# One rotated image of the key rows instead of two, and another order of the start-up transfers, in an attention and expert layer

### What is the reference?

```python
rel = arange(t)[None, :] - arange(t)[:, None]
rel_pos = clip(rel + 64, 0, 127)
p2c_pos = clip(-rel + 64, 0, 127)
scores = einsum('bhqd,bhkd->bhqk', Q, K) * scale
c2p = take_along_axis(einsum('bhqd,shd->bhqs', Q, pos_key) * scale, rel_pos)
p2c = take_along_axis(einsum('bhkd,shd->bhks', K, pos_query) * scale, p2c_pos).swapaxes(-1, -2)
probs = softmax(scores + c2p + p2c)
ctx = einsum('bhqk,bhkd->bhqd', probs, V)
```

### What was edited?

The image of the keys is kept once, its columns rotated by 64 (keys 64 to 511, then 0 to 63), so that the first segment and the head of the second are one run of 512 columns. The other 384 columns of the second segment are made in SBUF by VectorE, `fill_keys`, once for a group of four heads: the first segment's columns times a number for each partition plus another (0 or 1 both, by the kind of row). The k parts are written to one image, and a stack takes two DMAs and not three. TensorE writes the k projection in two pieces in rotated order; a `memset` of 32 x 64 clears part of the end rows, and TensorE waits for `k_whole` before each pair of heads.

At the start the constant rows are expanded on all 128 partitions and written by one DMA an image, 2 KB a partition, and not from 16 partitions with 1 KB rows; SyncE waits for them after the q parts and not before; two of the six gap clears go ahead of the k parts and the others right behind them, without a wait for the second stack; x of batches 1 to 7 is loaded by ScalarE's queue behind the gaps; the small loads move from the first stacks to slot 4 and the 910 KB pad load to the end of the attention; a `memset` of `winp` is dropped.

```diff
-K_END_ROWS = 30, 31, 38
+K_END_ROWS = (30, 31, 38), (39, 46, 47)
...
-        qk_img = dram("qk_rows", [3, 2 * H, HROWS, T], BF16).ap()
+        qk_img = dram("qk_rows", [2, 2 * H, HROWS, T], BF16).ap()
...
-        fixed_sb = sb("fixed_sb", [2 * D, 3])
+        fixed_sb = sb("fixed_sb", [P, 8])
...
-        k_rows = sb("k_rows", [P, RPAIRS, 2, KW], BF16)
+        k_rows = sb("k_rows", [P, RPAIRS, 2 * KW], BF16)
...
-        N_STACK = 3
-        N_PARTS = 9 + 6
+        N_STACK = 2
+        N_PARTS = 6 + 6
...
-            for img in (1, 2):
-                dst = bass.AP(qk_img.tensor, img * IMG + j * T, [[ROW_STEP * T, P], [step * T, count], [1, T]])
-                eng.dma_start(dst, part[i][:, 1, :].unsqueeze(1).to_broadcast([P, count, T])).then_inc(parts_out, 16)
+            dst = bass.AP(qk_img.tensor, IMG + j * T, [[ROW_STEP * T, P], [step * T, count], [1, T]])
+            eng.dma_start(dst, part[i][:, 1, :].unsqueeze(1).to_broadcast([P, count, T])).then_inc(parts_out, 16)
...
-            dst = bass.AP(qk_img.tensor, IMG + K_END_ROWS[i] * T, [[IMG, 2], [HROWS * T, 2 * H], [1, T]])
+            first, second = K_END_ROWS[0][i], K_END_ROWS[1][i]
+            dst = bass.AP(qk_img.tensor, IMG + first * T, [[(second - first) * T, 2], [HROWS * T, 2 * H], [1, T]])
...
-            sp.wait_ge(img_fixed, 16 * 6)
             for i in range(3):
                 sp.wait_ge(first_parts, i + 1)
                 write_q_parts(sp, i)
+            sp.wait_ge(img_fixed, 16 * 2)
             sp.wait_ge(tab_out, 16 * 6)
-            sp.wait_ge(tab_zeroed, 16 * 4)
+            sp.wait_ge(tab_zeroed, 16 * 2)
...
-                for b in range(1, B):
-                    sp.dma_start(x_all[:, b * NB:(b + 1) * NB, :], x[b].rearrange("(n p) c -> p n c", p=P)).then_inc(xall_in, 16)
...
-                sp.dma_start(slots_dram[E * REGION:SLOTS_DRAM, :].rearrange("(a b) w -> a (b w)", a=P),
-                             pads[E * TR:PADS * P, :].rearrange("(a b) w -> a (b w)", a=P)).then_inc(dummies_out, 16)
...
-                else:
-                    sp.wait_ge(zero_set, 2)
...
-                sp.dma_start(q_rows[:, g0:g0 + 2, :], qk_img[0, h0:h0 + QG].rearrange("(g a) r t -> (a r) g t", a=2)).then_inc(done, 16)
-                for seg in range(2):
-                    k0 = SPAN * (1 - seg)
-                    sp.dma_start(k_rows[:, g0:g0 + 2, seg, :],
-                                 qk_img[2 - seg, h0:h0 + QG, :, k0:k0 + KW].rearrange("(g a) r t -> (a r) g t", a=2)).then_inc(done, 16)
+                for dst, img in ((q_rows, 0), (k_rows, 1)):
+                    sp.dma_start(dst[:, g0:g0 + 2, 0:T], qk_img[img, h0:h0 + QG].rearrange("(g a) r t -> (a r) g t", a=2)).then_inc(done, 16)
...
+                if u == 4:
                     later_loads()
...
+            sp.dma_start(slots_dram[E * REGION:SLOTS_DRAM, :].rearrange("(a b) w -> a (b w)", a=P),
+                         pads[E * TR:PADS * P, :].rearrange("(a b) w -> a (b w)", a=P)).then_inc(dummies_out, 16)
...
-                mm(o, w_in[:, k, :], hT[:, :]).then_inc(aux_ps, 1)
+                if k == 0:
+                    mm(o, w_in[:, 0, :], hT[:, :]).then_inc(aux_ps, 1)
+                else:
+                    mm(o[:, 0:KW], w_in[:, 1, :], hT[:, SPAN:T])
+                    mm(o[:, KW:T], w_in[:, 1, :], hT[:, 0:SPAN]).then_inc(aux_ps, 1)
...
-                            off = (t - 1) * P if t > 0 else KW - SPAN
-                            left = k_rows[lo:hi, k % RPAIRS, :, :].rearrange("p s t -> p (s t)")[:, off:off + P]
+                            off = ((t - 1) % NB) * P
+                            left = k_rows[lo:hi, k % RPAIRS, off:off + P]
...
+                pe.wait_ge(k_whole, heads[0] // QG + 1)
...
-                            mm(ps[:, bank, 0:cut], q, k_rows[lo:hi, k % RPAIRS, 1, 0:cut], True, False)
+                            mm(ps[:, bank, 0:cut], q, k_rows[lo:hi, k % RPAIRS, KW:KW + cut], True, False)
...
-                            mm(ps[:, bank, cut:T], q, k_rows[lo:hi, k % RPAIRS, 0, cut - SPAN:KW], False, False)
+                            mm(ps[:, bank, cut:T], q, k_rows[lo:hi, k % RPAIRS, cut - SPAN:KW], False, False)
...
-            for i in range(3):
-                act.activation(q_rows[0:2 * D, i, :], fixed_sb[:, i:i + 1].to_broadcast([2 * D, T]), ACT.Copy).then_inc(rows_fixed, 1)
+            for c0, t0, t1 in ((0, 0, T), (2, 0, KW), (4, KW, T)):
+                i = min(c0, 2)
+                act.activation(q_rows[:, i:i + 2, t0:t1], fixed_sb[:, c0:c0 + 2].unsqueeze(2).to_broadcast([P, 2, t1 - t0]),
+                               ACT.Copy).then_inc(rows_fixed, 1)
...
             act.wait_ge(rows_fixed, 4)
-            for j in range(2):
-                for i in range(3):
-                    dst = bass.AP(qk_img.tensor, i * IMG + (NP + j) * T, [[ROW_STEP * T, D], [HROWS * T, H], [1, T]])
-                    act.dma_start(dst, q_rows[D * j:D * (j + 1), i:i + 1, :].to_broadcast([D, H, T])).then_inc(img_fixed, 16)
-                for k in range(2):
-                    dst = bass.AP(tab_img.tensor, k * H * HROWS * P + (NP + j) * P, [[ROW_STEP * P, D], [HROWS * P, H], [1, P]])
-                    act.dma_start(dst, q_rows[D * j:D * (j + 1), 3:4, 0:P].to_broadcast([D, H, P])).then_inc(tab_zeroed, 16)
-            act.wait_ge(img_fixed, 16 * 6)
+            for k in range(2):
+                dst = bass.AP(qk_img.tensor, k * IMG + NP * T, [[ROW_STEP * T, P], [1, 2 * T]])
+                act.dma_start(dst, q_rows[:, 2 * k:2 * k + 2, :].rearrange("p j t -> p (j t)")).then_inc(img_fixed, 16)
+                dst = bass.AP(tab_img.tensor, k * H * HROWS * P + NP * P, [[ROW_STEP * P, P], [1, 2 * P]])
+                act.dma_start(dst, q_rows[:, 4, 0:2 * P]).then_inc(tab_zeroed, 16)
+            act.wait_ge(zero_set, 1)
+            clear_gaps(0)
+            clear_gaps(1)
             for i in range(2):
                 act.wait_ge(first_parts, 4 + i)
                 write_k_parts(act, i)
             act.wait_ge(qk_parts, 1)
             write_k_parts(act, 2)
-            act.wait_ge(zero_set, 1)
-            clear_gaps(0)
-            clear_gaps(1)
-            act.wait_ge(stacked[1], stack_count(1))
             for s in range(2, SK):
                 clear_gaps(s)
             act.dma_start(bass.AP(skew_dram, SK * 8 * P * WIN, [[1, P]]), winc[0:1, 0:P]).then_inc(gaps_zeroed, 16)
+            for b in range(1, B):
+                act.dma_start(x_all[:, b * NB:(b + 1) * NB, :], x[b].rearrange("(n p) c -> p n c", p=P)).then_inc(xall_in, 16)
...
-            pool.memset(winp[:, :, :, :], 0.0)
...
+                dve.wait_ge(aux_read, read_count("ends", n))
+                dve.memset(e_f[6 * H:P, KW:T], 0.0).then_inc(e_cut, 1)
...
+            def fill_keys(g):
+                g0 = 2 * (g % RING)
+                dve.wait_ge(stacked[g % RING], stack_count(g))
+                dve.tensor_scalar(k_rows[:, g0:g0 + 2, T:2 * KW], k_rows[:, g0:g0 + 2, 0:2 * KW - T],
+                                  fixed_sb[:, 6:7], fixed_sb[:, 7:8], ALU.mult, ALU.add).then_inc(k_whole, 1)
...
+                        if u % QG == 0 and 0 <= u // QG + 1 < NG:
+                            fill_keys(u // QG + 1)
```

More of the change, by code:

```diff
@@ L219, in adaln_layer @@
         rowsb = sb("rowsb", [P, 5, C])
-        bn2 = sb("bn2", [P, NB, 6])
+        bn2 = bn_all
         mv2 = sb("mv2", [P, NB, 2])
@@ L294, in adaln_layer @@
         x_in_ld, xn_done = sem("x_in_ld"), sem("xn_done")
-        split, qk_parts, e_parts, parts_out = sem("split"), sem("qk_parts"), sem("e_parts"), sem("parts_out")
+        e_cut, qk_parts, e_parts, parts_out, k_whole = sem("e_cut"), sem("qk_parts"), sem("e_parts"), sem("parts_out"), sem("k_whole")
         stacked = [sem(f"stacked{i}") for i in range(RING)]
@@ L625, in step_cols @@
                 c0 = NB * H
[L626 to L629, removed]
+                for t in range(NB):
+                    k0 = ((t - 1) % NB) * P
+                    last = mm(o[:, c0 + t * H:c0 + (t + 1) * H], qk[:, 1, k0:k0 + P], step_vec[:, 1, :])
                 last.then_inc(aux_ps, 1)
@@ L843, in _ @@
             for u in range(-H, NH + 3):
-                if u == 0:
+                if u == H:
                     pe.wait_ge(loads, 16 * LOADS)
@@ L1152, in split_ends @@
             def split_ends(n):
-                pool.wait_ge(aux_read, read_count("ends", n))
+                pool.wait_ge(e_cut, n + 1)
                 for i in range(3):
@@ L1220, in _ @@
             dve.memset(eps_sb[:, :], EPS).then_inc(consts, 1)
-            dve.memset(q_rows[:, 3, :], 0.0).then_inc(rows_fixed, 1)
+            dve.memset(q_rows[:, 4, :], 0.0).then_inc(rows_fixed, 1)
             links = [0]
@@ L1491, in _ @@
                 for side in range(2):
-                    dve.tensor_scalar(ends[:, k, side, 0:H], own_sb[:, :], end[k][side], scale, ALU.mult, ALU.mult)
+                    if (k, side) == (1, 1):
```

(13 more changed lines are left out.)

### What did one profiled run look like?

The page is one execution under the profiler, slowest core; times in us unless marked ns, Lnnn a source line. Parts: engine busy times, 40 slices in busy tenths (PEclk is TensorE's granted clock), DMA queues, the critical chain, the costliest instruction groups (busy, mean ns, idle before and its releaser), DMA issues.

```text
span 1189.1 us, 25687 instructions
## 1 busy us (share of the span) xinstructions
PE 1028.8 (87%) x8503; PEld 740.8 (62%) x8503; DVE 730.5 (61%) x2098; ACT 732.3 (62%) x1317; POOL 606.0 (51%) x569
## 2 busy tenths in 40 slices
PE   4129899989989997998999899989898988999995
PEld 3016565756656565665656566666565557999985
DVE  6257567758767775876786587668665464333332
ACT  2016677777778677778777777878797512333332
POOL 3148345655954775495478549646333220444441
PEclk9999899999999999999899899989999999999998
DMA  5979999998999899999989999999994251666656
GB/s 113 266 246 311 298 324 324 299 319 289 320 311 341 269 330 301 321 305 312 329 277 330 300 351 287 317 313 306 313 293 150 86 152 63 203 203 203 202 178 226
DMA packets 335430, 317.45 MB, mean 267 GB/s; under 512 B 22163, under 2 KB 307412, under 8 KB 335156
## 3 DMA queue, kind: packets, MB, share of 16 engines
q1 hardware_dynamic: 321202, 300.39, 79.7%
q0 software_dynamic: 4544, 9.38, 2.2%
q10 hardware_dynamic: 9554, 6.04, 2.1%
HBM read 206.98 MB, written 110.75 MB: 267 GB/s over the span
## 4 chain that ended last, share of the span: by engine, by line
PE 48%; DMA 19%; SPq 12%; DVE 11%; issue 6%; ACT 2%; ACTq 1%; POOL 1%; DVEq 0%; POOLq 0%
PE ps L580 31%; DMA winc<-skewed 9%; PE ps L702 9%; DMA skewed<-stage 5%; PE ps L583 5%; DVE score L1326 3%; SPq L350 3%; DVE stage L1315 3%; SPq L359 2%; SPq L344 2%; SPq L355 1%; PE ps L722 1%; SPq L440 1%; DMA skewed<-winc 1%; DMA pT<-expert_rows 1%
## 5 line engine op out<-in xcount | busy, mean ns | idle before, releaser
L1135 POOL TENSOR_TENSOR mask_t<-mask_sb,D_sb 128x512 f32<-128x512 f32 x256 | 263.1, 1049 | 344.3 <-DVE stage L1315 322.2
L1326 DVE CUSTOM_DVE_ANT_0 score<-ps,winc 128x512 f32<-128x512 f32 x512 | 331.3, 686 | 118.3 <-PE ps L583 97.4
L998 ACT ACTIVATE score<-score,low 128x512 f32<-128x512 f32 x512 | 342.6, 723 | 61.4 <-DVE low L1326 60.2
L992 ACT ACTIVATE pT<-ps 128x512 f32<-128x512 f32 x512 | 279.3, 596 | 138.0 <-PE ps L702 136.4
L702 PE MATMUL ps<-id_sb,score 128*128 128x128 f32 x2048 | 279.4, 281 | 10.1 <-ACT pT L992 10.0
L702 PEld LDWEIGHTS ps<-id_sb,score 128*128 128x128 f32 x2048 | 243.2, 148 | 12.8 <-issue 10.7
L1315 DVE TENSOR_TENSOR stage<-ps,mask_t 128x512 f32<-128x512 f32 x256 | 166.4, 685 | 65.4 <-DMA skewed<-stage 50.0
L580 PE MATMUL ps<-pT 128*128 128x128 f32 (+1 forms) x940 | 161.0, 328 | 7.8 <-DMA pT<-in_wpq 7.0
L583 PE MATMUL ps<-id_sb,winp 128*128 128x128 f32 x792 | 167.7, 297 | 0.0
L580 PEld LDWEIGHTS ps<-pT 128*128 128x128 f32 x940 | 145.0, 191 | 20.1 <-DMA pT<-in_wpq 7.0
L580 PE MATMUL ps<-k_rows,q_rows 64*128 64x192 bf16 (+3 forms) x1024 | 103.9, 281 | 52.4 <-DVE low L1326 25.9
(11 more groups left out here) (191 smaller groups left out, 1043.6 us busy)
## 6 DMA issues: line engine op xcount, KB each, us to landing
skewed<-stage SPq DMA_DIRECT2D x256, 256.0 KB, 5.6
winp<-skewed SPq DMA_DIRECT2D x128, 512.0 KB, 5.7
winc<-skewed SPq DMA_DIRECT2D x128, 512.0 KB, 7.5
pT<-in_w_cat SPq DMA_DIRECT2D x39, 576.0 KB, 4.0
k_rows<-qk_rows SPq DMA_DIRECT2D x64, 224.0 KB, 4.0
qk_rows<-part SPq DMA_DIRECT2D x22, 384.0 KB
q_rows<-qk_rows SPq DMA_DIRECT2D x32, 256.0 KB, 3.4
qk_rows<-part SPq DMA_DIRECT2D x22, 256.0 KB
```

The lines of the kernel that those rows point to most:

```text
L992: act.activation(pT[:, u % NPT, :, i * P:(i + 1) * P], ps[:, PT_BANK + o % 2, :].rearrange("p (n q) -> p n q", n=NB), ACT.Copy).then_inc(p ...
L998: act.activation(score[:, o % NS, :], score[:, o % NS, :], ACT.Exp, scale=-1.0, bias=low[:, o % NS:o % NS + 1]).then_inc(exps, 1)
L1135: pool.tensor_tensor(mask_t[:, raw_count(u, side) % 4, :, :], mask_sb[:, :].unsqueeze(1).to_broadcast([P, NB, P]), D_sb[:, n % 2, side, :, ...
L1326: dve.tensor_tensor_reduce(score[:, o % NS, :], ps[:, ring_bank("s", o), :], winc[:, w0:w0 + T], -1.0, 3.0e38, ALU.add, ALU.min, low[:, o ...
```

### What were the times without the change?

| what | value |
|---|---|
| median of three runs | 1185.39 us (1184.03 to 1186.63) |
| the profiled execution, its own time | 1190.89 us |
| its span in the profile | 1189.1 us |
| busy: TensorE, VectorE, ScalarE, GpSimd | 1028.8, 730.5, 732.3, 606.0 us |
| mean granted TensorE clock | 0.968 |
| bytes moved by DMA | 317.45 MB, 267 GB/s over the span |

### What was expected?

The prediction took TensorE and the DMA engines to be both at their limit in the attention. Attention savings, start savings and added fills summed as 1185 - 21 - 11 + 4 = 1157 us, range 1138 to 1177 us.

### Did it help?

Change in run time: +2.6%.

The changed kernel took 1216.30 us (median of 4 runs, 1215.42 to 1220.44) against 1186.01 us for the kernel before: 1.0264 times as long, 95% interval 1.0236 to 1.0292. The forecast was 1157 us. The profiled execution took 1220.44 us, with a span of 1218.6 us.

The account below looks back on a forecast made before the run.

Parts of the forecast that it names:

- 32 fills like the 685 ns of `stage`, 22 us of VectorE, of which 4 reach the chain: Attention: 32 added `fill_keys` on VectorE, priced like `stage` at 22 us, about 4 us of it reaching the chain.
- the slower outcome: Attention and start: saved bytes hidden behind TensorE, all 22 us of fills appear, 1192 us; slower by over 0.2% given 0.07.
- The start: Start: shorter wait for constant rows and a first skewed write not held by the gaps, 11 us saved.
- the moved loads: Loads moved to other places, counted as nothing, like the split k projection.
- The traffic: Attention: about 12 MB of 317 MB less and half of L350's issues gone, 21 us saved, stacks included.
- the argument from bytes: Attention: fewer bytes and issues help in part; 39 us if DMAs alone set the pace, 21 us taken.
- 0.88 for faster: Whole kernel: chance 0.88 of being faster by over 0.2%, against 0.05 for within 0.2% and 0.07 for slower.

### Why was the prediction wrong?

**The direction.** The forecast was 1157 us; the kernel took 1216 us, 2.6% longer than before. Two things cost it, both in the attention and both in places where neither bytes nor instruction counts show them: fills (the VectorE operation that makes the second key segment, once for four heads) that were blocked beside GpSimd, and writes of the k end rows that ran on 2 DMA engines. With one of every four fills moved by half a slot (a slot is one head of one batch) the changed kernel took 1188.1 us; with each write of the k end rows made as two DMAs, 1184.3 us; with both, 1155.5 us. That is the main cause, in two halves of some 30 us that add: 60 us, against some 30 us that the change saves.

**The fill was mis-sized: "32 fills like the 685 ns of `stage`, 22 us of VectorE, of which 4 reach the chain".** The price of a free fill was right: with the eight in slot 0 of a batch moved, all 32 took 21.7 us. But in the changed kernel they took 37.6 us, because in slot 0 of five batches the fill began while GpSimd ran two masks and a split of q and k back to back, and took 3.4 to 4.08 us instead of 0.47. `stage`, from which the price came, reads PSUM and took 693 ns at the longest of 256 in the kernel before, on the same engine in the same slots. In the fill's position VectorE releases TensorE. In the batch that was looked at, TensorE was then busy 4.97 of 9 us and worked at the lower clock (0.50) in the following 4 us. The five batches took 10.0 us for slot 0 where the kernel before took 6.2, and 8.2 us for slot 1 where it took 6.1. So 16 us of blocked fills cost some 30 us. The step that failed is the claim that only 4 us of the fills reach the chain. The prediction had the slower outcome in view, VectorE held ahead of `stage` and the minimum, but priced it by the fills' own 22 us and came to 1192 us; it had neither the block nor the clock.

**The end rows were left out of the sum.** The prediction does not mention them and gave them no term; their bytes and their number stay the same, but their destination changed shape. Before, the two rows of a k end lay one image apart, and an image is exactly 32 head blocks, so the dimensions 2 and 32 were one even run of 64 rows. In one image the two rows lie some rows apart, and 2 remains as the outermost dimension. Two DMAs of 32 rows each, three issues more a batch, brought the median issue of the untouched q ends behind them from 1.30 to 0.52 us, and the landing of the first skewed write behind the group from 7.14 to 5.45 us; slot 8, which waits for it, fell from 12.2 to 8.6 us, and the kernel from 1216.3 to 1184.3 us. The count of small packets, up by 720 = 48 x 16 - 24 x 2, says that the single write ran on 2 of the 16 DMA engines and the two on all of them. That it was 16 engines on the old images is counted too: of the 1248 small packets by which the kernel with the start's part alone exceeds the changed one, 336 = 24 x (16 - 2) are left for these writes. Its slot 8 took 9.0 us. Why the engine count lengthens the issue of the next write was not tested.

**The start: right in direction, and about twice too high.** The forecast was 11 us, from constant rows written sooner and gaps cleared later. The second batch's q projection stands 11.9 us earlier in the changed kernel. With the start's part alone, on the old three images, the time was 1181.9 us, 6 us less than before (ratio 0.9951, 0.9922 to 0.9979): the start gained 13.1 us, and the first batch gave 5.6 back. Why it does was not settled. The prediction counted the moved loads as nothing; nine of them now stand ahead of the slot that lost most, but that they are the cause is not shown.

**The traffic: right in kind.** The forecast took 21 us for 12 MB less and half the part issues. The page shows 12.9 MB less. With the two stalls gone, the kernel is 0.0202 below the one that has only the new start (0.9749 against 0.9951), 24 us for the image with its fills, where the forecast had 21 - 4 = 17 us. That the kernel with both repairs, 1155.5 us, lies within 2 us of the forecast of 1157 is in part luck: the start was worth 5 us less than forecast and the image 7 us more. While the stalls stood they outweighed these gains: the DMA engines' share in the stretch from 160 to 800 us fell to 0.87, where it was 0.97 before; with both removed it was 0.95.

**The chance.** With two limits at once, TensorE and the DMAs, the argument from bytes is an argument about the queue's average, and 0.88 for faster was too sure: a new instruction on an engine that releases TensorE, and a rewritten access pattern, each had a price that only the place or the shape tells.

### What carries over to other kernels?

A VectorE operation that goes from SBUF to SBUF with one input should be placed by GpSimd's timeline and not only by VectorE's: beside several GpSimd tensor instructions in a row it took up to eight times its own length (4.08 against 0.47 us), and half a slot earlier 0.65 us. When a DMA's pattern is rewritten, look at the outermost dimension that is left, not at bytes and issue counts: two rows of 32 blocks that no longer merge into 64 left the write on 2 engines, and the writes queued behind it paid too. The q ends still have that shape, so splitting them as well is the next thing to try; no run here did. Both show in the trace as a duration that differs from its neighbours' of the same form, shortest against longest, which a mean hides.

### What did the runs show of the hardware that was not expected?

A 128 x 768 bf16 `tensor_scalar` on VectorE waited through three GpSimd instructions that followed each other without a gap (293.88 to 297.78 us) and not only through the one that ran when it was issued; it took 4.08 us against 0.47 alone. It was not so everywhere: another fill got in between two GpSimd instructions that stood as close (211.17 us), and took 0.89 us.

A stall of some 4 us cost more than itself: TensorE's granted clock was 0.50 in the 4 us after it, and the next slot took 8.5 us instead of 6.1. Where the clock stood at 0.50 for a shorter time, that slot took 7.7 us; with the fill moved, and the clock at 1.00, it took 6.1 again.

A DMA on 2 engines went with a longer issue of the next one in SyncE's queue: an untouched write of 64 KB took 1.30 us to issue behind such writes and 0.52 us behind those on 16, and three issues more made the whole group shorter (6.2 us from 325.83 to 331.98 us, against 7.6 us).
